# Attention and a mixture of experts in one kernel: a rewritten order on four engines, early ranks of two experts, and seven fill matmuls at the start

## The chip, the cores and the metric

The kernel runs on all 8 cores of one Trainium2 chip. Each core computes one half of the 128 output columns of one of the four batch entries. The metric is the device time of the slowest core, in microseconds (us), as a median over runs. The engines of a core are called PE (TensorE), DVE (VectorE), ACT (ScalarE), POOL (GpSimd) and SP (SyncE). A bank is one of the eight accumulation banks that PE writes and DVE and ACT read.

## What is computed

The reference, cut to what matters (S = 512 tokens, D = 128, 16 heads of 8, E = 8 experts of 512 inner columns, each taking its 128 best tokens):

```python
mod = (_silu(c) @ wmod).reshape(B, 6, 1, -1)
sa, ca, ga, sb, cb, gb = (mod[:, i] for i in range(6))
ga = (2 * (ga >= 0) - 1) * jnp.maximum(jnp.abs(ga), 0.25)      # gb likewise
h = _layernorm(x) * (1 + ca) + sa
q, k, v = heads(h @ Wq.T), heads(h @ Wk.T), heads(h @ Wv.T)
q, k = rope(q), rope(k)
probs = softmax(causal(q @ k.T * SCALE))
x = x + ga * ((probs @ v) @ Wo.T)
h = _layernorm(x) * (1 + cb) + sb
affinity = softmax(h @ gate_w.T)                                # per token over experts
gating, idx = top_k(affinity.T, 128)                            # per expert over tokens
x_in = h[idx]
y = (silu(x_in @ w_gate.T) * (x_in @ w_up.T)) @ w_down.T        # per expert
x = x + gb * scatter_add(idx, gating * y)
```

## The kernel before, in words

Every engine has its own program, written out by hand, in `build`; engines wait for each other by semaphores. For the eight banks a table `BANKS` says in which order which result uses which bank: `when_free` waits until the former user of the bank has been read, `when_full` until it has been written, `when_read` until this use has been read. The order of the calls in an engine's program is the order of its work.

Start. SP issues the loads. POOL builds the identities (L311 to L315). PE waits for the modulation weights, computes shift and scale of the first layer norm (`modulation`, L613), issues one fill (`warm_up`, L604, a bf16 product of the identity that nobody reads), turns the normalised x (L626), and after ACT has made h_t from that (L451) computes k, k_turned, q and q_turned for both halves of the tokens (L634). DVE rotates the first half (L1048 to L1059), ACT and POOL the second.

Attention. The work is cut into eleven units (`UNITS`): a tile t of 128 queries and one, two or four sets of heads; units 0 and 1 have two sets of tile 1, unit 2 has four sets of tile 0, units 3 to 6 have one set each of tile 2, units 7 to 10 of tile 3. Each unit passes through: `first_scores` on PE (products at L645, then mask products at L649 that add the causal mask), `take_maxima` on DVE (L1088, four reductions, one for each of four row groups), `turn_maxima` on PE (L700) and `place_maxima` on DVE (L1096), which puts the maximum into spare rows of the queries, `second_scores` on PE (L663, the scores transposed and with the maximum taken off), `exponentiate` on ACT (L487, four of them), `mask_unit` on POOL (L360), and `weigh` on PE (L722). All four row groups are issued in turn, so a block of scores needs all four of its banks nearly at once and fills them nearly at once:

```python
for n in range(5 * len(UNITS[u][1])):
    for i in range(RT):
        max_scores(u, i, n)
```

The units are handled in the order of their numbers. The gates and the second modulation (`finish("gates", 0)`, L738 to L741, read by `take_gates`, L1068 to L1073) come between the first weighing and unit 2's second scores.

Output tail, for three groups of token tiles (tiles 0 and 1, tile 2, tile 3): PE turns the heads, DVE divides by the row sums (`norm_output`), PE turns them back (`normed`), ACT copies, PE projects (`project`), DVE adds x and takes mean and variance (`add_residual`, `centre`, L1113 to L1127), PE turns the result (`centred`), ACT copies, PE computes the logits (`route`, L773), DVE and ACT make the affinity of the experts from them (`take_logits`, `soften`, `take_affinity`, L1136 to L1148). For the last group two fills go ahead of five of these steps (`finish_warm`). For the second half of the kernel POOL and ACT cut the normalised tokens into three bf16 parts (`normalise` to `second_rest`).

Experts. For an expert e PE spreads its affinities over all partitions (`spread_affinity`), DVE compares every token with every other in four passes of 512, 384, 256 and 128 columns (`rank_tokens`, L1204), PE sums up (`count`, L885), DVE makes ranks and one-hot rows (`place_tokens`, L1215, L1222), PE gathers the tokens (L899), ACT applies shift and scale, PE computes gate and up (L927, L939), then down (L953) and the scatter (L969). Ahead of the first count stand the turning of the core's own columns (`turn_halves`) and five fills. The loop over the experts in PE's program is:

```python
for e in range(E):
    gate(e)
    if e + 1 < E:
        count(e + 1)
    if e + 2 < E:
        spread_affinity(e + 2)
    up(e)
    ...
```

## Time and profile before

| what | value |
|---|---|
| time, median of 3 runs | 121.81 us (121.76 to 122.95) |
| the profiled execution's own time | 122.47 us |
| its span, first to last instruction, slowest core | 119.7 us |
| spans of the eight cores | 118.4 to 119.7 us |
| mean granted TensorE clock of the cores | 0.957 to 0.986 |

The span leaves out what lies before the first and behind the last instruction, 2.77 us here. A row of the timeline gives the start, the length, the engine, the line of the code, the output and input by the program's names, the shape and, in brackets, how long the engine had been idle before and what ended that. Matrix products of 32-bit numbers appear as two passes each, so a row can show twice the number of calls. The granted clock is a share of 2.4 GHz: 1.00 is 2.4 GHz, 0.50 is 1.2 GHz, and a value in between is a stretch that had both.

### The profile page before, as it was taken

How to read it: one execution, taken by the hardware profiler on the slowest of the kernel's cores; microseconds unless marked ns; L12 is line 12 of the kernel's file. 1: busy time of each engine (PE TensorE's matmuls, PEld its weight loads, DVE VectorE, ACT ScalarE, POOL GpSimd, SP SyncE). 2: the span in 40 equal slices, each digit the busy share in tenths (PEclk: the TensorE clock that was granted, in tenths of full speed). 3: DMA queues.
4: the chain of work that ended last, by engine and by line, in shares of the span. 5: the costliest groups of instructions: out<-in, count | busy, mean ns of one | idle time of the engine just before them, and what ended most of it. 6: DMA issues, size and time to landing. Idle time of an engine off the chain costs nothing.

```text
span 119.7 us, 4145 instructions; the slowest of 8 cores (118.4 to 119.7 us)
## 1 busy us (share of the span) xinstructions
PE 104.3 (87%) x1686; PEld 83.5 (70%) x1686; DVE 76.0 (63%) x261; ACT 53.2 (44%) x122; POOL 35.6 (30%) x88
## 2 busy tenths in 40 slices
PE   0489989998999989899996754999999999999981
PEld 0358779776677568678883422479898998999960
DVE  5846499763775297597213443694988978879331
ACT  4533761660616543562987327114423333333320
POOL 6230496232093102204354446000023033033120
PEclk9999999999859999999999996569999999999999
DMA  3892000046206553634500000000000000000001
GB/s 98 140 257 75 0 5 5 3 149 173 121 5 214 158 140 151 227 83 165 198 5 5 0 0 0 0 0 5 0 3 5 0 0 5 0 0 5 0 0 47
DMA packets 2610, 7.34 MB, mean 61 GB/s; under 512 B 416, under 2 KB 928, under 8 KB 2592
## 3 DMA queue, kind: packets, MB, share of 16 engines
q1 hardware_dynamic: 2448, 7.07, 20.0%
q8 instruction: 13, 0.21, 0.7%
q14 instruction: 5, 0.04, 0.1%
q10 hardware_dynamic: 144, 0.01, 0.1%
HBM read 6.95 MB, written 0.13 MB: 59 GB/s over the span
## 4 chain that ended last, share of the span: by engine, by line
PE 72%; DVE 15%; ACT 6%; issue 4%; POOL 1%; DVEq 0%; ACTq 0%
PE bank L645 9%; PE bank L663 9%; PE bank L722 8%; PE bank L939 7%; PE bank L927 6%; PE bank L634 5%; PE bank L899 5%; DVE maxima L1088 4%; PE bank L649 4%; PE bank L604 3%; PE bank L953 3%; ACT probs L487 3%; PE bank L969 3%; PE bank L885 2%; DVE beats L1204 2%
## 5 line engine op out<-in xcount | busy, mean ns | idle before, releaser
L1088 DVE TENSOR_REDUCE maxima<-bank 128x1 f32<-128x384 f32 (+3 forms) x44 | 25.6, 636 | 9.4 <-PE bank L649 9.4
L487 ACT ACTIVATE probs<-bank 128x512 f32<-128x512 f32 (+1 forms) x44 | 21.0, 565 | 13.4 <-PE bank L663 13.4
L360 POOL TENSOR_SCALAR_AFFINE_SELECT probs<-probs 128x512 f32<-128x512 f32 x16 | 9.9, 635 | 32.5 <-ACT probs L487 32.5
L645 PE MATMUL bank<-k_sets,q_pairs 32*128 32x256 f32 (+3 forms) x128 | 17.1, 466 | 0.2
L1204 DVE SCALAR_TENSOR_TENSOR beats<-bank,affinity,later 128x512 bf16<-128x512 f32 (+3 forms) x32 | 15.7, 547 | 1.4 <-PE bank L860 1.4
L663 PE MATMUL bank<-q_pairs,k_sets 32*128 32x128 f32 x320 | 13.0, 285 | 1.3 <-DVE q_pairs L1096 0.7
L663 PEld LDWEIGHTS bank<-q_pairs,k_sets 32*128 32x128 f32 x320 | 10.8, 186 | 2.8 <-DVE q_pairs L1096 1.1
L722 PE MATMUL bank<-probs,v_sb 128*32 128x128 f32 x320 | 11.5, 290 | 0.9 <-ACT probs L487 0.9
L645 PEld LDWEIGHTS bank<-k_sets,q_pairs 32*128 32x128 f32 x128 | 8.5, 184 | 3.3 <-DVE maxima L1088 1.2
L577 ACT ACTIVATE x_exp<-bank,modulate 128x128 f32<-128x128 f32 x8 | 3.7, 457 | 16.0 <-PE bank L899 16.0
L432 POOL CAST y_parts<-y 128x64 bf16<-128x64 f32 x7 | 1.7, 236 | 30.2 <-DVE y L1250 30.2
L722 PEld LDWEIGHTS bank<-probs,v_sb 128*32 128x32 f32 x320 | 8.7, 115 | 2.1 <-issue 1.3
L927 PE MATMUL bank<-x_exp,weights 128*128 128x128 f32 x64 | 9.2, 287 | 0.0
L939 PE MATMUL bank<-x_exp,weights 128*128 128x128 f32 x64 | 9.1, 286 | 0.0
L649 PEld LDWEIGHTS bank<-bits_sb 32*128 32x128 bf16 x256 | 6.9, 94 | 3.1 <-issue 2.3
L939 PEld LDWEIGHTS bank<-x_exp,weights 128*128 128x128 f32 x64 | 7.8, 191 | 1.4 <-issue 1.4
L649 PE MATMUL bank<-bits_sb 32*128 32x64 bf16 (+3 forms) x256 | 8.4, 199 | 0.0
L1241 DVE TENSOR_TENSOR inner<-bank,silu 128x512 f32<-128x512 f32 (+1 forms) x9 | 5.7, 633 | 4.2 <-PE bank L939 4.1
L927 PEld LDWEIGHTS bank<-x_exp,weights 128*128 128x128 f32 x64 | 7.7, 191 | 0.5
L594 ACT ACTIVATE silu<-bank 128x512 f32<-128x512 f32 (+1 forms) x9 | 4.9, 550 | 6.8 <-PE bank L927 6.8
L604 PE MATMUL bank<-ident_b 128*128 128x512 bf16 x16 | 6.0, 475 | 2.0 <-DVE o_norm L1106 0.6
L899 PE MATMUL bank<-onehot,xn_parts 128*128 128x128 bf16 x96 | 7.1, 226 | 0.1
(140 smaller groups left out, 167.8 us busy)
## 6 DMA issues: line engine op xcount, KB each, us to landing
weights<-in_expert_w SPq DMA_DIRECT2D x8, 640.0 KB, 4.6
rope_sb<-in_rope SPq DMA_DIRECT2D x2, 256.0 KB, 6.5
x_sb<-in_x SPq DMA_DIRECT2D x1, 256.0 KB, 2.7
attn_sb<-in_attn_w SPq DMA_DIRECT2D x1, 256.0 KB, 5.3
wmod_sb<-in_wmod SPq DMA_DIRECT2D x1, 256.0 KB, 6.6
wmod_sb<-in_wmod SPq DMA_DIRECT2D x1, 128.0 KB, 2.9
attn_sb<-in_attn_w SPq DMA_DIRECT2D x1, 128.0 KB, 6.3
out_x<-result SPq DMA_DIRECT2D x1, 128.0 KB, 1.7
```

The lines of the kernel that those rows point to most:

```text
L360: last = pool.affine_select(out=w, in_=w, compare_op=ALU.is_ge, fill=0.0, base=0, pattern=[[0, RT], [1, 128]], channel_multiplier=-1)
L487: act.activation(probs[:, u % 4, i, 0:width(u)], bank[:, bank_of("exp", u, i), 0:width(u)], ACT.Exp, scale=SCALE).then_inc(free[bank_of("e ...
L604: pe.matmul(bank[:, k, :], ident_b[:, :], ident_b[:, :].unsqueeze(1).to_broadcast([128, T, 128]), start=True, stop=True)
L645: last = pe.matmul(at[:, n, :], q_pairs[rt, j // 2, t * 128:(t + 1) * 128], k_sets[rt, j, 0:128 * (t + 1)], start=(n == 0), stop=False)
L649: last = pe.matmul(at[:, slot, 128 * t + 32 * c:128 * (t + 1)], shifted[rt, 96 - 32 * c:224 - 32 * c], causal[rt, 0:128 - 32 * c], start=F ...
L663: last = pe.matmul(at[:, slot, kt * 128:(kt + 1) * 128], k_sets[rt, j, kt * 128:(kt + 1) * 128], q_pairs[rt, j // 2, t * 128:(t + 1) * 128 ...
L722: last = pe.matmul(bank[rows(i), k, column:column + 128], v_sb[:, kt, SETS * i + j, :], probs[:, u % 4, i, at:at + 128], start=(u == WEIGH ...
L899: last = pe.matmul(bank[:, 2, 0:SLOTS], xn_parts[:, t, n, :], onehot[:, e % 2, t, :], start=(t == 0 and n == 0), stop=(t == T - 1 and n == ...
L927: last = pe.matmul(tiles_of(to)[:, k, :], weights[:, e, k * 128:(k + 1) * 128], x_exp[:, e % 2, :], start=True, stop=True)
L939: last = pe.matmul(tiles_of(to)[:, k, :], weights[:, e, INNER + k * 128:INNER + (k + 1) * 128], x_exp[:, e % 2, :], start=True, stop=True)
L1088: dve.tensor_reduce(to, scores, AX.X, ALU.max).then_inc(free[bank_of("max", u, i)], 1)
L1204: last = dve.scalar_tensor_tensor(out=beats[:, e % 2, t, 0:width], in0=bank[:, 0, t * 128:S], scalar=affinity[:, t, e:e + 1], in1=later[:, ...
```

## The change

The change does four things.

- Fills. `WARM_UP` goes from (0, 1, 5) to (7, 1): seven fills in front of the modulation. The fills ahead of the last group's steps and of the first count are arranged anew: two, one, one and three by `keep_warm`, behind or between the steps, and two ahead of the first count.
- Order. The calls in the programs of PE, DVE, ACT and POOL stand in another order, and the table of banks is another. Unit 4 and 5 are scored before 3, unit 10 before 8; the second half's queries are projected behind unit 0's first scores; the gates come ahead of unit 0's second scores. POOL masks unit 10 row group by row group.
- Mask products. A unit's sets are masked by one product over all its sets in place of one for each.
- Early ranks. For experts 0 and 1 the affinities of the first three tiles are spread and compared as soon as they exist (`spread_early`, `rank_early`); when the fourth tile's are there, `rank_rest` takes what is left, and `count` adds the column sums of `losers`. The one-hot rows are released one tile at a time, and the gather waits for each. `turn_parts` moves behind the first gating sum and waits for expert 1's comparisons, since it uses their bank.

The diff, cut to its core (a line of the table of banks stands for the table):

```diff
-WARM_UP = (0, 1, 5)
+WARM_UP = (7, 1)
+
+EARLY = 2
+SPREAD_IN = (0, 7)
+LAST_IN = (5, 4)
...
-    modulation:0=0 xn:0=1 xn:1=2 k:0=3 k_turned:0=4 q:0=5 q_turned:0=6 k:1=7
+    modulation:0=3 xn:0=7 xn:1=2 k:0=0 k_turned:0=4 q:0=5 q_turned:0=6 k:1=1
...
-                    slot, c = divmod(n - steps, RT)
-                    last = pe.matmul(at[:, slot, 128 * t + 32 * c:128 * (t + 1)],
-                                     shifted[rt, 96 - 32 * c:224 - 32 * c], causal[rt, 0:128 - 32 * c],
-                                     start=False, stop=(n == 5 * steps - 1))
+                    c = n - steps
+                    last = pe.matmul(at[:, :, 128 * t + 32 * c:128 * (t + 1)], shifted[rt, 96 - 32 * c:224 - 32 * c],
+                                     causal[rt, 0:128 - 32 * c].unsqueeze(1).to_broadcast([ROWS, steps, 128 - 32 * c]),
+                                     start=False, stop=(c == RT - 1))
...
+            def spread_early(e):
+
+                k = SPREAD_IN[e]
+                when_free(pe, "spread", e)
+                pe.wait_ge(aff_ready, 2)
+                for t in range(T - 1):
+                    last = pe.transpose(tiles_of(k)[:, t, :], affinity[:, t, e:e + 1].to_broadcast([128, 128]), ident[:, :])
+                last.then_inc(early_spread, 1)
...
+            def keep_warm(n):
+
+                when_free(pe, "idle", 0)
+                warm_up(n, bank_of("idle", 0))
...
             first_scores(0)
-            project_values()
+            project(1, 1, "q_turned")
+            project(1, 0, "q")
...
             first_scores(1)
+            first_scores(2)
             turn_maxima(0, 0)
-            first_scores(2)
+            finish("gates", 0)
             second_scores(0, 0)
+            project_values()
...
-            finish_warm(2, "heads", 2)
-            finish("centred", 1)
-            finish_warm(2, "normed", 2)
             finish("route", 1)
-            finish_warm(2, "project", 2)
-            finish_warm(2, "centred", 2)
-            finish_warm(2, "route", 2)
...
+            finish("heads", 2)
+            keep_warm(2)
+            finish("normed", 2)
+            keep_warm(1)
+            finish("project", 2)
+            spread_early(0)
+            spread_early(1)
+            finish("centred", 2)
+            keep_warm(1)
+            finish("route", 2)
+            turn_halves()
+            keep_warm(3)
...
             spread_affinity(0)
-            turn_halves()
-            warm_up(WARM_UP[2], 3)
+            spread_affinity(1)
+            warm_up(2, 3)
             count(0)
-            spread_affinity(1)
             gather(0)
...
+            def rank_early(e, t):
+
+                if t == 0:
+                    dve.wait_ge(early_spread, e + 1)
+                    dve.wait_ge(consts, 4)
+                width = S - 128 - t * 128
+                last = dve.scalar_tensor_tensor(out=beats[:, e % 2, t, 0:width], in0=bank[:, SPREAD_IN[e], t * 128:S - 128],
+                                                scalar=affinity[:, t, e:e + 1], in1=later[:, 0:width],
+                                                op0=ALU.is_le, op1=ALU.mult, accum_out=beaten[:, e, t:t + 1])
...
+            def rank_rest(e):
+
+                of = SPREAD_IN[e]
+                dve.wait_ge(aff_ready, 3)
+                dve.tensor_scalar(losers[:, e, :], bank[:, of, 0:S - 128], affinity[:, T - 1, e:e + 1], None,
+                                  ALU.is_lt, ALU.add, accum_out=below[:, e:e + 1]).then_inc(early_below, 1)
+                dve.wait_ge(aff_spread, e + 1)
+                dve.scalar_tensor_tensor(out=beats[:, e % 2, T - 1, 0:128], in0=bank[:, LAST_IN[e], 0:128],
+                                         scalar=affinity[:, T - 1, e:e + 1], in1=later[:, 0:128],
+                                         op0=ALU.is_le, op1=ALU.mult, accum_out=beaten[:, e, T - 1:T]).then_inc(beats_ready, 1)
```

How the order differs, at three places. The start of PE's program (bank<-ident_b is a fill, sc,wmod_sb the modulation, ident,xn the transposes, h_t,attn_sb the projections, k_sets,q_pairs and bits_sb first scores and masks); before:

```order
L613 MATMUL bank<-sc,wmod_sb 128x1 x2
L604 MATMUL bank<-ident_b 128x512
L626 MATMUL bank<-ident,xn 128x128 x4
L634 MATMUL bank<-h_t,attn_sb 128x256 x8
L645 MATMUL bank<-k_sets,q_pairs 128x256 x8
L649 MATMUL bank<-bits_sb 128x128 x4
```

With the change, the same place of PE's program:

```order
L651 MATMUL bank<-ident_b 128x512 x7
L660 MATMUL bank<-sc,wmod_sb 128x1 x2
L651 MATMUL bank<-ident_b 128x512
L673 MATMUL bank<-ident,xn 128x128 x4
L680 MATMUL bank<-h_t,attn_sb 128x256 x6
L700 MATMUL bank<-k_sets,q_pairs 128x256 x8
L704 MATMUL bank<-bits_sb 128x2x128 x4
L704 MATMUL bank<-bits_sb 128x2x96 x4
L704 MATMUL bank<-bits_sb 128x2x64 x4
L704 MATMUL bank<-bits_sb 128x2x32 x4
L680 MATMUL bank<-h_t,attn_sb 128x256 x2
```

Seven fills have come to the front, two of the eight projections stand behind the first unit's scores, and the masks cover two sets each.

Next, PE around unit 2 (128x128 x16 of k_sets,q_pairs are its first scores); before, from unit 0's turned maxima (ident,maxima) on, the sixteen rows of masks left out:

```order
L700 MATMUL bank<-ident,maxima 128x128
L645 MATMUL bank<-k_sets,q_pairs 128x128 x16
...
L663 MATMUL bank<-q_pairs,k_sets 128x128 x16
L700 MATMUL bank<-ident,maxima 128x128
L645 MATMUL bank<-k_sets,q_pairs 128x384 x4
```

With the change, the same stretch of PE's program (the row of wmod_sb,sc and the two of sc,wmod_sb are the gates and the second modulation, attn_sb,h_t the values):

```order
L700 MATMUL bank<-k_sets,q_pairs 128x128 x16
L704 MATMUL bank<-bits_sb 128x512 x4
L704 MATMUL bank<-bits_sb 128x4x96 x4
L704 MATMUL bank<-bits_sb 128x4x64 x4
L704 MATMUL bank<-bits_sb 128x4x32 x4
L755 MATMUL bank<-ident,maxima 128x128
L802 MATMUL bank<-wmod_sb,sc 128x128
L805 MATMUL bank<-sc,wmod_sb 64x1 x2
L660 MATMUL bank<-sc,wmod_sb 128x1 x2
L718 MATMUL bank<-q_pairs,k_sets 128x128 x16
L742 MATMUL bank<-attn_sb,h_t 128x128 x4
L755 MATMUL bank<-ident,maxima 128x128
```

Unit 2's first scores have moved ahead of unit 0's turned maxima, the gates and the values to the two sides of unit 0's second scores.

Last, DVE from the last x_centred to expert 0's one-hot rows; before:

```order
L1127 TENSOR_SCALAR x_centred<-x,moments 128x128
L1136 SCALAR_TENSOR_TENSOR logits<-bank,rstd,logit_shift 128x8
L1141 TENSOR_REDUCE soft<-logits 128x1
L1146 RECIPROCAL soft<-soft 128x1
L1148 TENSOR_TENSOR affinity<-soft 128x8
L1204 SCALAR_TENSOR_TENSOR beats,beaten<-bank,affinity,later 128x512
L1204 SCALAR_TENSOR_TENSOR beats,beaten<-bank,affinity,later 128x384
L1204 SCALAR_TENSOR_TENSOR beats,beaten<-bank,affinity,later 128x256
L1204 SCALAR_TENSOR_TENSOR beats,beaten<-bank,affinity,later 128x128
L1212 TENSOR_TENSOR fixed<-small_sb,beaten 128x4
L1215 TENSOR_TENSOR rank<-bank,fixed 128x4
L1222 TENSOR_SCALAR onehot<-bits_sb,rank 128x128 x4
```

With the change, DVE from behind the last x_centred and variance to expert 0's last comparison:

```order
L1240 SCALAR_TENSOR_TENSOR beats,beaten<-bank,affinity,later 128x384
L1240 SCALAR_TENSOR_TENSOR beats,beaten<-bank,affinity,later 128x256
L1240 SCALAR_TENSOR_TENSOR beats,beaten<-bank,affinity,later 128x128
L1246 TENSOR_TENSOR fixed<-small_sb,beaten 128x3
L1215 SCALAR_TENSOR_TENSOR logits<-bank,rstd,logit_shift 128x8
L1220 TENSOR_REDUCE soft<-logits 128x1
L1240 SCALAR_TENSOR_TENSOR beats,beaten<-bank,affinity,later 128x384
L1240 SCALAR_TENSOR_TENSOR beats,beaten<-bank,affinity,later 128x256
L1225 RECIPROCAL soft<-soft 128x1
L1227 TENSOR_TENSOR affinity<-soft 128x8
L1240 SCALAR_TENSOR_TENSOR beats,beaten<-bank,affinity,later 128x128
L1246 TENSOR_TENSOR fixed<-small_sb,beaten 128x3
```

Three passes of expert 0 stand ahead of the last logits and two of expert 1 ahead of the last affinity; behind these twelve rows follow one 384-wide and one 128-wide pass for expert 0, then its ranks.

## Rows read from the trace of the kernel before

**Rows 1.** Page, its first line and the busy times of part 1.

```profile
span 119.7 us, 4145 instructions; the slowest of 8 cores (118.4 to 119.7 us)
...
PE 104.3 (87%) x1686; PEld 83.5 (70%) x1686; DVE 76.0 (63%) x261; ACT 53.2 (44%) x122; POOL 35.6 (30%) x88
```

**Rows 2.** Timeline of the start: start us, us, engine, line, what [idle before <-releaser].

```profile
1.62 0.29 POOL L315 TENSOR_SCALAR_AFFINE_SELECT ident<-ident 128x128 f32<-128x128 f32 x1
...
4.24 0.99 PE L613 MATMUL bank<-sc,wmod_sb 128*128 128x1 f32 x4 [4.24 <-DMA wmod_sb<-in_wmod]
...
5.09 0.59 PE L604 MATMUL bank<-ident_b 128*128 128x512 bf16 x1
...
7.95 5.46 PE L634 MATMUL bank<-h_t,attn_sb 128*128 128x256 f32 x16 [0.16 <-ACT h_t L451]
9.26 0.42 DVE L1048 TENSOR_TENSOR rotated<-bank,rope_sb 128x256 f32<-128x256 f32 x1 [1.99 <-PE bank L634]
...
11.73 0.42 DVE L1048 TENSOR_TENSOR rotated<-bank,rope_sb 128x256 f32<-128x256 f32 x1 [0.40 <-PE bank L634]
...
13.35 1.15 PE L645 MATMUL bank<-k_sets,q_pairs 32*128 32x256 f32 x16
```

**Rows 3.** Windows of core 1: us, each engine's busy time, then PEclk (granted clock).

```profile
8.00:9.00 1.00, 1.00 (x3) 0.82 (x4) 0.00 (x0) 0.40 (x1) 0.00 (x0) 1.00 0.84 312
32.00:34.00 2.00, 2.00 (x31) 1.19 (x27) 0.76 (x3) 1.01 (x3) 0.83 (x2) 0.51 0.00 0
76.00:80.00 4.00, 3.92 (x31) 2.46 (x29) 2.70 (x13) 0.00 (x1) 0.00 (x0) 0.52 0.00 0
```

**Rows 4.** Timeline of the attention stage: scores, reductions, exponentials, weighing.

```profile
19.14 0.87 PE L649 MATMUL bank<-bits_sb 32*128 32x64 bf16 x57
...
29.96 1.15 PE L663 MATMUL bank<-q_pairs,k_sets 32*128 32x128 f32 x26 [0.62 <-DVE gate_floor L1071]
...
37.29 1.95 DVE L1088 TENSOR_REDUCE maxima<-bank 128x1 f32<-128x384 f32 x4 [1.80 <-PE bank L649]
...
42.40 1.88 DVE L1088 TENSOR_REDUCE maxima<-bank 128x1 f32<-128x512 f32 x3
...
43.37 1.66 PE L645 MATMUL bank<-k_sets,q_pairs 32*128 32x512 f32 x6
43.62 1.64 ACT L487 ACTIVATE probs<-bank 128x384 f32<-128x384 f32 x4 [2.23 <-PE bank L663]
...
45.53 1.52 PE L722 MATMUL bank<-probs,v_sb 128*32 128x128 f32 x48
...
48.17 1.14 PE L645 MATMUL bank<-k_sets,q_pairs 32*128 32x512 f32 x8
...
50.52 1.17 PE L663 MATMUL bank<-q_pairs,k_sets 32*128 32x128 f32 x32 [0.33 <-DVE q_pairs L1096]
```

**Rows 5.** Timeline from the last weighing to the first expert's up projection.

```profile
64.17 1.13 PE L722 MATMUL bank<-probs,v_sb 128*32 128x128 f32 x32 [0.72 <-ACT probs L487]
...
70.17 0.28 DVE L1127 TENSOR_SCALAR x_centred<-x,moments 128x128 f32<-128x128 f32 x1
...
73.09 0.17 DVE L1148 TENSOR_TENSOR affinity<-soft 128x8 f32<-128x8 f32 x1
...
74.62 0.75 DVE L1204 SCALAR_TENSOR_TENSOR beats<-bank,affinity,later 128x512 bf16<-128x512 f32 x1 [1.37 <-PE bank L860]
...
75.30 0.61 DVE L1204 SCALAR_TENSOR_TENSOR beats<-bank,affinity,later 128x384 bf16<-128x384 f32 x1
75.39 2.34 PE L604 MATMUL bank<-ident_b 128*128 128x512 bf16 x5
...
77.52 0.45 PE L885 MATMUL bank<-ones_b,beats 128*128 128x1 bf16 x10
...
79.00 1.21 PE L899 MATMUL bank<-onehot,xn_parts 128*128 128x128 bf16 x12
...
82.46 1.16 PE L939 MATMUL bank<-x_exp,weights 128*128 128x128 f32 x8
```

More of the change, by code:

```diff
@@ L82 @@
-    max:10:0=6 max:10:1=4 max:10:2=3 max:10:3=7 out:4=2 centred:0=6 exp:8:0=5 exp:8:1=1
-    exp:8:2=0 exp:8:3=4 turn:6=7 heads:1=3 out:5=6 exp:9:0=1 exp:9:1=3 exp:9:2=5
-    exp:9:3=7 normed:1=1 route:0=4 exp:10:0=3 exp:10:1=0 exp:10:2=2 exp:10:3=5 out:6=1
-    project:1=3 heads:2=1 centred:1=3 normed:2=1 route:1=3 project:2=1 centred:2=1 route:2=1
+    modulation:0=3 xn:0=7 xn:1=2 k:0=0 k_turned:0=4 q:0=5 q_turned:0=6 k:1=1
+    k_turned:1=3 max:0:0=5 max:0:1=6 max:0:2=0 max:0:3=4 q_turned:1=1 q:1=3 max:1:0=5
@@ new lines @@
+    exp:4:0=2 exp:4:1=7 exp:4:2=0 exp:4:3=4 heads:0=6 turn:4=3 out:3=2 max:8:0=3
+    max:8:1=0 max:8:2=4 max:8:3=1 normed:0=3 exp:6:0=5 exp:6:1=6 exp:6:2=7 exp:6:3=2
+    project:0=3 turn:5=1 exp:5:0=6 exp:5:1=5 exp:5:2=4 exp:5:3=0 max:9:0=2 max:9:1=1
+    max:9:2=7 max:9:3=3 shift:0=5 centred:0=4 exp:7:0=0 exp:7:1=6 exp:7:2=2 exp:7:3=5
+    out:4=1 route:0=0 exp:8:0=6 exp:8:1=3 exp:8:2=7 exp:8:3=4 turn:6=5 exp:9:0=5
+    exp:9:1=6 exp:9:2=2 exp:9:3=3 heads:1=1 out:5=7 normed:1=1 exp:10:0=6 exp:10:1=5
@@ L86 @@
+    exp:10:2=4 exp:10:3=0 project:1=1 out:6=5 centred:1=0 route:1=0 heads:2=5 idle:0=3
+    normed:2=5 project:2=5 spread:0=0 spread:1=7 centred:2=5 route:2=5 halves:0=4
 """
@@ L97, in bank_uses @@
             uses[name] = (k, total[k])
-            total[k] += 1
+            if name[0] not in ("idle", "spread"):
+                total[k] += 1
     return uses, total
@@ new lines, in mask_unit @@
+            def mask_unit(u, first=0, end=RT):
+                t, sets = UNITS[u]
+                if u == N_UNITS - 1:
+                    for i in range(first, end):
+                        when_read(pool, "exp", u, i)
+                        w = probs[:, u % 4, i, 128 * t:128 * t + 128]
+                        last = pool.affine_select(out=w, in_=w, compare_op=ALU.is_ge, fill=0.0, base=0,
+                                                  pattern=[[1, 128]], channel_multiplier=-1)
+                    if end == RT:
+                        last.then_inc(masked, 1)
+                    return
@@ L627, in _, with project @@
                 last.then_inc(full[bank_of("xn", half)], 1)
-            pe.wait_ge(in_qk, 16)
-            for half, columns in enumerate(HALVES):
-                when_read(pe, "xn", half)
-                for m, name in ((2, "k"), (3, "k_turned"), (0, "q"), (1, "q_turned")):
-                    when_free(pe, name, half)
-                    pe.matmul(bank[:, bank_of(name, half), 0:S // 2], attn_sb[:, m, :], h_t[:, columns],
-                              start=True, stop=True).then_inc(full[bank_of(name, half)], 1)
+            def project(half, m, name):
+                when_read(pe, "xn", half)
+                when_free(pe, name, half)
+                pe.matmul(bank[:, bank_of(name, half), 0:S // 2], attn_sb[:, m, :], h_t[:, HALVES[half]],
+                          start=True, stop=True).then_inc(full[bank_of(name, half)], 1)
+            pe.wait_ge(in_qk, 16)
+            project(0, 2, "k")
+            project(0, 3, "k_turned")
+            project(0, 0, "q")
+            project(0, 1, "q_turned")
+            project(1, 2, "k")
+            project(1, 3, "k_turned")
             def max_scores(u, i, n):
@@ new lines, in _ @@
+            keep_warm(2)
[9 more added lines that the diff above has]
+            keep_warm(3)
+            def spread_affinity(e):
+                if e < EARLY:
+                    last = pe.transpose(bank[:, LAST_IN[e], 0:128],
+                                        affinity[:, T - 1, e:e + 1].to_broadcast([128, 128]), ident[:, :])
```

386 lines of the change are left out of this document (213 added, 173 removed).

## The prediction, made before the changed kernel was run

> **What bounds the kernel now.** I read the page first. TensorE (PE) is busy for 104.3 us of a span of 119.7 us on the slowest core, VectorE (DVE) for 76.0 [rows 1]. So PE is the engine to follow, and the question is where it waits or runs slowly. Then I read the timeline in three stages, and the windows for the granted clock.
>
> The start, up to the first scores at 13.35: the eight matmuls of the first half's projections (k, k_turned, q, q_turned) set it. DVE takes k at 9.26 and q_turned only at 11.73, after idling for PE [rows 2], so a projection (two passes of PE) took (11.73 - 9.26) / 3 = 0.82 us. All sixteen passes end at 7.95 + 5.46 = 13.41; the last eight therefore took about 13.41 - 11.6 = 1.8, or 0.45 a projection. That is the step from 1.2 to 2.4 GHz in the middle of the stretch, although the granted clock already reads 1.00 there [rows 3]; no change of it had been recorded by then, so at the start I trust the durations.
>
> The attention stage, from 13.35 to the end of the last weighing at 64.17 + 1.13 = 65.30 [rows 2, 5], lasts 51.95 us. PE waits here for banks that DVE frees: the first scores of unit 8 are issued from 43.37, the last reduction of unit 7 ends at 42.40 + 1.88 = 44.28, and the weighing behind those scores starts at 45.53, 1.25 after it; undisturbed the same block takes about 1.28 (1.14 for the products, then the end of the masks) [rows 4]. So a block of first scores starts when DVE has freed its last bank, plus 0.1 to 0.15. The gates stand in front of unit 2's second scores: PE idles and continues at 29.96, released by gate_floor [rows 4]. At 32 to 34 the clock is granted at 0.51, which is 1.2 GHz [rows 3].
>
> The tail, from 65.30 to the first up projection at 82.46, takes 17.16 us [rows 5]. Last x_centred ends at 70.45 (call it C), last affinity at 73.26 = C + 2.81, the count of expert 0 starts at 77.52 although its comparisons, started at 74.62, end near 76.6: five fills, 2.34 us together at half clock (0.52), stand in between [rows 3, 5]. After 82.46 comes a loop over the experts that the change leaves as it is.
>
> **The change, part by part.**
>
> *Seven fills in front of the modulation.* PE has nothing to do before 4.24 [rows 2]. A fill at half clock costs 2.34 / 5 = 0.47 [rows 5]; seven from 1.91 (the identity is finished at 1.62 + 0.29 [rows 2]) end at about 5.2, so the modulation slips by 1.0 to about 6.2. Its cover is the wait for xn: the transposes and h_t lie before 7.95, and DVE reads the modulation only between its second and third xn. I cost this slip at nothing; without the cover it would cost up to 1.0. If the clock is up by 7.95, the four projections take 4 x 0.45 = 1.8 instead of 3.3, and DVE becomes the limit: four rotations and two sums of 0.42 and two query masks, about 3.2 us from 8.8 (7.95 + 0.45, and the 0.4 that lay between k's second pass and DVE before). First scores then start at 12.1, a gain of 1.25. If it is not up, the gain is 0 or -0.1. The kernel ends with its slowest core; I take 0.65, between the two.
>
> *The rows that tell whether the fills suffice* are the single fill of 0.59 at 5.09 and PE's work from 4.24 to 7.95, after which the projections still ran at 1.2 GHz [rows 2]: that work was followed by projections at half clock, and no row of before shows seven fills in its place. The Trainium skill (TensorE: Matmul & The Clock Gate, Part 1: The HAM clock gate) says that the chip's watch over TensorE's activity runs on its own beat and does not begin anew with a program, so that the moment of the rise differs from run to run. By that rule one of eight cores can still project at half clock, which is the first rival below; the sum with it has 0 in place of 0.65.
>
> *The attention stage in the new order.* Work removed: the mask matmuls of the three multi-set units go from 128 to 48. Unit 2's 57 took 0.87 [rows 4]; with the same columns in a quarter of the instructions between 0.2 and 0.87 is left, I take 0.5, and 0.1 less for each of units 0 and 1. I walked the new order block by block with the rows' durations: first scores 1.3 (two sets), 1.85 (unit 2), 1.1 (others); second scores 1.17 for 32 passes and three quarters of it for 24; weighing 1.0 for 32 passes (1.52 for 48); reductions 1.95 or 2.5 a unit (three take 1.88); exponentials 1.64 or 2.07 (= 1.64 x 512 / 384, less the fixed part) [rows 4]; and 0.1 to 0.15 for each hand-over. From a start at 12.1, the blocks where PE waits are:
> unit 2's first scores, for unit 0's reductions, 16.1 to 18.1; unit 4's, for unit 0's exponentials, to 23.7; second scores of 1, for the copy of the values, to 25.0; first scores of 5, for unit 4's reductions, to 26.95; of 3, for unit 5's, to 29.25; of 6, for unit 3's, to 32.1; of 7 to 34.55; of 10, for unit 7's reductions, to 38.15; of 8, for unit 4's exponentials, to 42.2; second scores of 6 to 44.4, of 5 to 46.3; first scores of 9 to 47.4; second scores of 7 to 49.6, of 8 to 52.0, of 9 to 54.4, of 10 to 57.35; then the projection of group 1 and the last three weighings with a transpose between, to 61.05.
> That is 48.95 us against 51.95: a gain of 3.0. The gates no longer stall PE (their maximum falls into the projection of the values), unit 2 is scored early and unit 10 before unit 8, so the reductions run ahead. DVE has some 31 us of work in the 34 from its first reduction to unit 9's last one: this is tight. If DVE slips, the gain falls to 0; if the masks cost their lower bound and hand-overs are shorter, it rises to 4.0.
>
> *The output tail.* Before, four pairs of fills start at the very event for which the work behind them waits (heads, normed, project, route of group 2). A pair at full clock is half of 2 x 0.47 [rows 5], 0.47: four are 1.9. Now the fills follow the work and lie in the wait for DVE or ACT; the variance is computed behind x_centred, 0.15 more. Bounds 0.8 and 2.0; I take 1.5, so C is at 61.05 + 3.65 = 64.7.
>
> *Early ranks.* On DVE three passes of expert 0 (about 1.25: 0.54 from 75.30 on the row of 384, then 0.4 and 0.3) stand in front of the last logits, and two of expert 1 in front of the last affinity. The affinity comes at C + 3.5 in place of C + 2.8: 0.65 later. But what follows is short: the last early pass and its subtraction 0.6, losers (384 wide, 0.55 by the row of 384 in rows 5; a cheaper operation could take 0.4, a dearer 0.75), one 128-wide pass 0.4. Count at C + 5.3 against C + 7.07; with the one-hots released one at a time the gather starts at C + 6.3 against C + 8.55 [rows 5]. Then turn_parts waits for expert 1's comparisons, in front of the first gate: 0.5 lost again. The up projection starts at C + 9.8 against C + 12.0: a gain of 2.3 with the clock up. Fewer fills stand here than before, and before it was at 0.52 anyway; at half clock gather (1.21) and count (0.45) give back half of 1.66 less than before would [rows 3, 5]: 0.7 off, 1.6 left.
>
> *Sum:* 0.65 + 3.0 + 1.5 + 1.6 = 6.75 us. The profiled execution took 122.47 us, 2.77 more than its span, and lies 0.66 above the median of 121.81. 122.47 - 6.75 = 115.7 for such an execution, 115.1 for the median.
>
> **The rivals.**
> 1. *The fills do not help the slowest core.* For it: no row shows that the clock rises before the projections. Against: PE has about three more microseconds of matmuls before them. Time: 115.1 + 0.65 + 0.1 = 115.8.
> 2. *DVE bounds the new order.* For it: 31 of 34 us. Against: the same rule gave the end of unit 8's block within 0.1. The attention gain goes to 0: 118.1.
> 3. *Slower: TensorE is left at half clock in the attention stage.* Place: the waits of units 2, 4, 5 and 3, from 16 to 31 us; before, waits of this kind from 28.9 on came ahead of the drop at 32 [rows 3, 4]. A stretch at half clock costs at most half its length, so it must undo 6.75 and add 1.2: it decides from about 16 us at 1.2 GHz on, and gives 123.1 or more. Against: before, PE idled longer here and it fell once.
>
> **How the numbers follow.** Forecast 0.55 (its own range 113.3 to 116.6), rival 1 0.18, rival 2 0.20, rival 3 0.07. About 1% (1.2 us) is what a measurement of this kernel can tell from no change. A quarter of rival 2 (if the tail also gives little) ends within 1%: faster 0.88, same 0.05, slower 0.07. Low end: every term at its better bound, 1.25 + 4.0 + 2.0 + 2.3 = 9.55, of which I allow 9.3: 112.5. High end: start 0, attention 0, tail 0.8 + 1.6 = 2.4, rounded to 119.2.
>
> **What would show it.** Right: first scores at about 12.1 on most cores and projections at 0.45 each; last weighing ending near 61; x_centred 3.7 later; the gather at C + 6.3; up projection near 75; then 37.2 us as before. Wrong: projections at 0.82 (fills); a reduction row that ends each block of first scores with PE idle over 0.5 in most of them (rival 2); granted clock at 0.5 through 16 to 40 us (rival 3); the loop of the experts longer than 37.2 (a cause that I did not see).

## The result, and the profile after

The changed kernel takes 117.53 us (median of 4 runs, 116.68 to 118.46), the kernel before 122.22 in the runs beside it: the ratio is 0.9588, with a 95% interval of 0.9487 to 0.9688. It is faster, by 4.7 us; 6.75 were forecast, so the forecast of 115.1 was 2.4 too low. 117.53 lies inside the range given (112.5 to 119.2) and outside the forecast's own one (113.3 to 116.6). The profiled execution took 118.03 us. (Ratios and their intervals leave disturbed runs out; medians are over all runs.)

The page of the slowest core after, its first line and part 1, answers to [rows 1]:

```profile
span 116.2 us, 3988 instructions; the slowest of 8 cores (110.0 to 116.2 us)
...
PE 103.9 (89%) x1607; PEld 83.1 (72%) x1607; DVE 76.8 (66%) x267; ACT 53.5 (46%) x122; POOL 35.6 (31%) x90
```

PE has 79 instructions less and is busy for nearly as long as before (104.3), in a span that is 3.5 shorter. The first thing to see is the spread: 110.0 to 116.2, where before had 118.4 to 119.7. The view of the cores, after:

```profile
core 0: 110.0 us, clock 1.000
core 1: 114.8 us, clock 0.955
...
core 5: 112.8 us, clock 0.997
...
core 7: 116.2 us, clock 0.955
```

One core does the whole program 6 us faster than another. Comparing core 7 with core 0, and with core 1 before, shows where the gain is and where it went.

*Start.* Timeline of PE after, core 7 in the first fence and core 0 in the second, in answer to [rows 2]:

```profile
1.97 3.17 PE L651 MATMUL bank<-ident_b 128*128 128x512 bf16 x7 [1.97 <-POOL ident L326]
4.93 0.85 PE L660 MATMUL bank<-sc,wmod_sb 128*128 128x1 f32 x4
...
7.96 3.91 PE L680 MATMUL bank<-h_t,attn_sb 128*128 128x256 f32 x12 [0.16 <-ACT h_t L486]
12.84 1.15 PE L700 MATMUL bank<-k_sets,q_pairs 32*128 32x256 f32 x16 [0.97 <-DVE q_pairs L1138]
```

```profile
7.82 2.83 PE L680 MATMUL bank<-h_t,attn_sb 128*128 128x256 f32 x12 [0.16 <-ACT h_t L486]
11.76 1.15 PE L700 MATMUL bank<-k_sets,q_pairs 32*128 32x256 f32 x16 [1.11 <-DVE q_pairs L1138]
```

The twelve passes take 2.83 at 2.4 GHz and 3.91 where the clock rises within them (a pass takes 0.63 us there up to 10.2, and 0.38 behind it). Five cores start their first scores at 11.75 to 11.99, the other three at 12.84, 13.01 and 13.70. Core 4, at 13.01, had its clock up early and lost it again: it is granted 0.52 from 9 to 12. Before it was 13.28 to 14.30.

*End of the attention stage.* Timeline of PE after, core 7, in the weighings (L777) that end the stage:

```profile
56.77 1.07 PE L777 MATMUL bank<-probs,v_sb 128*32 128x128 f32 x29
...
59.74 1.28 PE L777 MATMUL bank<-probs,v_sb 128*32 128x128 f32 x35 [1.90 <-issue]
...
61.21 1.85 PE L777 MATMUL bank<-probs,v_sb 128*32 128x128 f32 x32
```

PE stands still for 1.90 in the middle of its weighings, and no instruction releases it: "issue" means that nothing in the profile was being waited for. Seven of the eight cores have this wait, of 0.6 to 2.4 us; the kernel before has none on any core. Then the weighing of unit 10 takes 1.85 in place of 1.08: the clock has fallen.

*Clock.* Windows after, the first three of core 7, the last of core 0 (the column behind the brackets of POOL is the granted clock), in answer to [rows 3]:

```profile
58.00:60.00 2.00, 0.26 (x8) 0.26 (x12) 0.10 (x2) 1.12 (x6) 1.06 (x3) 1.00 0.00 0
60.00:65.00 5.00, 5.00 (x75) 3.44 (x68) 1.10 (x7) 1.79 (x7) 0.00 (x0) 0.66 0.02 3
...
75.00:80.00 5.00, 5.00 (x34) 4.42 (x34) 1.37 (x7) 1.08 (x2) 0.00 (x0) 0.50 0.01 3
```

```profile
75.00:80.00 5.00, 4.94 (x77) 4.39 (x74) 4.37 (x18) 1.83 (x4) 1.08 (x4) 1.00 0.02 5
```

From 75 to 80 core 7 issues 34 instructions at 0.50 (1.2 GHz), and core 0, which is 4.4 us further in its program by then, issues 77 at 1.00.

*Tail.* Timeline after, core 7, in answer to [rows 5]:

```profile
67.06 0.29 DVE L1205 TENSOR_SCALAR x_centred<-x,moments 128x128 f32<-128x128 f32 x1
...
70.76 0.40 PE L932 MATMUL bank<-ident,affinity 128*128 128x128 f32 x2 [1.23 <-DVE affinity L1227]
...
71.96 0.18 PE L960 MATMUL bank<-ones_b,beats 128*128 128x1 bf16 x1 [0.36 <-DVE beats L1256]
...
73.19 0.83 PE L977 MATMUL bank<-onehot,xn_parts 128*128 128x128 bf16 x12 [0.82 <-DVE onehot L1339]
...
74.80 1.91 PE L1007 MATMUL bank<-x_exp,weights 128*128 128x128 f32 x8
...
77.42 2.08 PE L1019 MATMUL bank<-x_exp,weights 128*128 128x128 f32 x8
```

The waits of 1.23, 0.36 and 0.82 are the places that the fills leave open. From the gate on (74.80) the same eight passes take 1.91 and 2.08 where core 0 needs 1.16.

The slowest core's span in the two profiled executions, part by part (ends read from such rows; C is the end of the last x_centred):

| part | before, core 1 | after, core 7 | gain | forecast gain | after, core 0 |
|---|---|---|---|---|---|
| to the first scores | 13.35 | 12.84 | 0.51 | 0.65 | 11.76 |
| to the end of the last weighing | 51.95 | 50.22 | 1.73 | 3.0 | 48.07 |
| to C | 5.15 | 4.29 | 0.86 | 1.5 | 4.06 |
| to the first up projection | 12.01 | 10.07 | 1.94 | 1.6 | 9.09 |
| to the end | 37.24 | 38.78 | -1.54 | 0 | 37.02 |
| span | 119.7 | 116.2 | 3.50 | 6.75 | 110.0 |

So three losses were to be explained: the wait at "issue", the clock after it and in the tail, and a start that some cores gain and others don't. Core 0 has only 0.8 of the first and nothing of the rest.

### The profile page after: what moved, and what is told of

Read it like the earlier page. It is cut to its first block and busy times, and to the rows that moved or that the text cites. A ratio compares the mean times of both kernels' runs of the same rounds, so it can differ in the third digit from the quotient of the medians.

```text
span 116.2 us, 3988 instructions; the slowest of 8 cores (110.0 to 116.2 us)
## 1 busy us (share of the span) xinstructions
PE 103.9 (89%) x1607; PEld 83.1 (72%) x1607; DVE 76.8 (66%) x267; ACT 53.5 (46%) x122; POOL 35.6 (31%) x90
## 5 line engine op out<-in xcount | busy, mean ns | idle before, releaser
L516 ACT ACTIVATE probs<-bank 128x512 f32<-128x512 f32 (+1 forms) x44 | 21.4, 566 | 11.4 <-PE bank L718 11.4
L389 POOL TENSOR_SCALAR_AFFINE_SELECT probs<-probs 128x512 f32<-128x512 f32 x15 | 9.3, 635 | 20.0 <-ACT probs L516 19.4
L700 PE MATMUL bank<-k_sets,q_pairs 32*128 32x256 f32 (+3 forms) x128 | 14.4, 461 | 1.1 <-DVE q_pairs L1138 1.0
L777 PE MATMUL bank<-probs,v_sb 128*32 128x128 f32 x320 | 12.0, 289 | 1.9 <-issue 1.9
L1315 DVE SCALAR_TENSOR_TENSOR beats<-bank,affinity,later 128x512 bf16<-128x512 f32 (+3 forms) x24 | 11.7, 543 | 0.0
L777 PEld LDWEIGHTS bank<-probs,v_sb 128*32 128x32 f32 x320 | 8.8, 114 | 3.3 <-issue 2.3
L1019 PE MATMUL bank<-x_exp,weights 128*128 128x128 f32 x64 | 10.1, 305 | 0.0
L1007 PE MATMUL bank<-x_exp,weights 128*128 128x128 f32 x64 | 10.0, 304 | 0.0
L700 PEld LDWEIGHTS bank<-k_sets,q_pairs 32*128 32x128 f32 x128 | 7.2, 184 | 3.5 <-issue 2.2
L1019 PEld LDWEIGHTS bank<-x_exp,weights 128*128 128x128 f32 x64 | 8.6, 208 | 1.6 <-issue 1.6
L1007 PEld LDWEIGHTS bank<-x_exp,weights 128*128 128x128 f32 x64 | 8.4, 205 | 0.6
L651 PE MATMUL bank<-ident_b 128*128 128x512 bf16 x17 | 6.9, 521 | 2.0 <-POOL ident L326 2.0
L704 PEld LDWEIGHTS bank<-bits_sb 32*128 32x128 bf16 x176 | 5.8, 93 | 2.8 <-issue 1.7
L977 PEld LDWEIGHTS bank<-onehot,xn_parts 128*128 128x128 bf16 x96 | 6.6, 104 | 1.0 <-POOL xn_parts L417 0.9
```

The source lines that it names most:

```text
L389: last = pool.affine_select(out=w, in_=w, compare_op=ALU.is_ge, fill=0.0, base=0, pattern=[[0, RT], [1, 128]], channel_multiplier=-1)
L516: act.activation(probs[:, u % 4, i, 0:width(u)], bank[:, bank_of("exp", u, i), 0:width(u)], ACT.Exp, scale=SCALE).then_inc(free[bank_of("e ...
L651: pe.matmul(bank[:, k, :], ident_b[:, :], ident_b[:, :].unsqueeze(1).to_broadcast([128, T, 128]), start=True, stop=True)
L700: last = pe.matmul(at[:, n, :], q_pairs[rt, j // 2, t * 128:(t + 1) * 128], k_sets[rt, j, 0:128 * (t + 1)], start=(n == 0), stop=False)
L704: last = pe.matmul(at[:, :, 128 * t + 32 * c:128 * (t + 1)], shifted[rt, 96 - 32 * c:224 - 32 * c], causal[rt, 0:128 - 32 * c].unsqueeze(1 ...
L777: last = pe.matmul(bank[rows(i), k, column:column + 128], v_sb[:, kt, SETS * i + j, :], probs[:, u % 4, i, at:at + 128], start=(u == WEIGH ...
```

## The experiments

**The wait in front of unit 9's weighing.** While it lasts, what has just ended? The queues of the DMA engines on core 7 after, from 50 to 56 in the first fence and from 57 to 58 in the second (packets, MB, share of 16 engines):

```profile
q1 hardware_dynamic: 325, 1.52, 88.2%
```

```profile
q1 hardware_dynamic: 33, 0.14, 33.4%
q8 instruction: 1, 0.02, 5.8%
```

The expert weights, which SP requests one by one behind the masks, fill the engines from 50 to 57, because the new order masks units 5 to 7 close together (they end at 47.3, 49.2 and 50.7 on core 1, against 46.1, 50.8 and 54.6 before). Just behind them one packet of an instruction queue moves. So the theory was: PE's own instructions come by DMA and are held up by the weights. Two kernels move the weights, one to each side.

Earlier:

```diff
-                sp.wait_ge(masked, e + 1)
+                sp.wait_ge(masked, (1, 2, 2, 3, 3, 4, 5, 5)[e])
```

> The changed kernel with the expert weights requested earlier: the eight requests lie at masks 1, 2, 2, 3, 3, 4, 5, 5 (about 23.5 to 39 us) in place of one behind each of the first eight masks (23.5 to 50.7, the last three close together). My theory: TensorE's wait of 0 to 2.4 us in front of the weighing of unit 9 (57 to 59 us), which no instruction released, is its own instructions being fetched behind that burst of weights; with the burst gone it is under 0.8 us on every core, the half clock that follows it on cores 1 and 7 at 60 to 65 goes, and the time is 0.5 to 2 us less than 117.5. Rival: the wait belongs to the place in the program and stays at 0.6 to 2.4 us, time unchanged. A third: it moves forward to a place beside the earlier requests.

It took 120.5 us, 0.9724 of before (0.9653 to 0.9796), against 0.9588; the two intervals overlap a little, so it is not shown to be slower. The wait at unit 9 is gone on all cores, and on four of them a new one stands beside the new requests. Timeline of PE, core 1 of this run, and two of its windows behind it (granted clock, share of the DMA engines and GB/s at the end):

```profile
35.90 0.50 PE L718 MATMUL bank<-q_pairs,k_sets 32*128 32x128 f32 x8 [0.78 <-issue]
...
44.42 1.14 PE L700 MATMUL bank<-k_sets,q_pairs 32*128 32x512 f32 x1 [1.79 <-issue]
```

```profile
40.00:44.00 4.00, 2.59 (x35) 1.24 (x33) 2.40 (x6) 1.37 (x4) 1.34 (x3) 1.00 0.94 310
44.00:46.00 2.00, 1.58 (x14) 0.57 (x15) 0.00 (x0) 0.00 (x0) 0.00 (x0) 0.63 0.87 197
```

The weights keep the DMA engines 94% busy from 40 to 44, PE waits, and the clock is at 1.2 GHz for most of the time from 44 to 51. This was the third expectation; the first one, that the time falls, missed. The four cores without such a wait do the attention stage in 46.9 to 47.2; the best core of the changed kernel that has one takes 48.0.

Later:

```diff
-                sp.wait_ge(masked, e + 1)
+                sp.wait_ge(*((masked, e + 1) if e < 5 else (gathered, e - 4)))
```

> The changed kernel with the weights of experts 5 to 7 requested after the gather of experts 0, 1 and 2 (about 70 to 80 us) in place of 47 to 51. My theory, that the burst of weights holds up TensorE's instructions: the wait in front of the weighing of unit 9 is under 0.8 us on every core, as with early requests; the time is 0.5 to 2 us less than 117.5 unless a wait of the same kind appears beside the new place, at 70 to 80. Rival, that the wait belongs to the program: it stays at 0.6 to 2.4 us and the time is unchanged.

It took 116.2 us, 0.9471 (0.9426 to 0.9516); alone this is at the edge of what can be told from 0.9588. What PE waits for from 13.9 to 64 us on core 1, after in the first fence and here in the second:

```profile
PE bank L777 <- issue: 2.4, 1, 2.4
```

```profile
PE bank L718 <- issue: 0.2, 1, 0.2
```

On five cores no such wait is left, on three one of 0.2, at another line. The attention stage takes 46.8 to 48.3, the slowest core's 50.2 is gone, and no wait of the kind appears at 70 to 80. That the wait goes where the weights go is shown by these two runs.

The packets say more. Core 7 starts its first scores at 12.84 in both kernels. In the changed one the packet of queue 8 shown above starts at 57.4, behind the weights; with late weights the packet of the same number, the seventh behind the first scores, starts at 52.7, where nothing else moves (queues of core 7 with late weights, 52 to 53):

```profile
q8 instruction: 1, 0.02, 6.4%
```

At 5.8% of 16 engines in 1 us the late packet takes 0.93, so it ends at 58.3, and PE goes on at 59.74, 1.4 later. On the seven cores with the wait PE goes on 1.3 to 1.6 after the end of that packet, which ends 44.1 or more after the core's first scores; on core 6, which has no wait, it ends at 43.5. And of the waits at "issue" of 0.2 or more between 14 and 100 us, in all fourteen traces, 54 in number, every one ends 1.2 to 1.6 after the end of a packet of 16 KB of this queue; the new waits with early weights, at 36 and 44, are among them. So PE waits for these packets, and the weights make them late. Which engine's instructions a packet carries the profile does not name; that they are PE's own is read from this timing.

The Trainium skill (Runtime: NRT & Kernel Launch, Instruction fetch mechanics) says that an engine's instructions are fetched by DMA in blocks of 16 KiB while it executes, at a cost that is mostly hidden. The trace agrees with the block (13 packets of queue 8 carry 0.21 MB on core 7) and differs on the cost: beside weights it was 0.6 to 2.4 us here.

**The fills in front of the modulation.** The changed kernel without them (`WARM_UP = (0, 1)`):

> The changed kernel with no fills in front of the modulation. My theory: the fills raise the clock before the projections on about half of the cores, and not on the slowest one every time. Without them first scores start near 13.3 to 13.7 on all cores (11.75 to 13.7 with them), the projections take 0.82 again, and the time is 0.3 to 1.0 us above the changed kernel's 117.5. Rival: the fills decide nothing for the slowest core (its loss comes later, from half clock in the tail): first scores later by about 1.3 on the warm cores, time within 0.3 us of 117.5.

116.52 us, 0.9511 (0.9474 to 0.9547): not slower than with them. First scores start at 12.85 to 13.41 on all cores. My theory fell, and the slowest core loses nothing. The same with the weights late:

> The kernel with late weights and no fills in front of the modulation. Theory one, from the run without front fills: the front fills are worth nothing to the slowest core; first scores at 12.85 to 13.4, time within 0.5 us of the 116.2 with them. Rival: once the waits of the attention stage are gone, the start is on every core's path and their loss costs 0.3 to 1.2 us.

116.56 us, 0.9488 (0.9433 to 0.9542) against 0.9471: the same. And the other way round, the kernel before with the seven fills:

> The kernel before with seven fills and nothing else of the change. My theory: first scores start near 12 on some cores and at 13.5 on others, the rest is carried over unchanged, and since the slowest core is the one that counts the gain is 0 to 1.0 us, I expect 0.5 (121.7 against 122.2). Rival: what is gained at the start is lost in the attention stage, where DVE then sets the pace: no core's last weighing ends earlier, time unchanged.

123.13 us, 1.0011 (0.9966 to 1.0055): no gain. Both expectations had a part wrong. First scores start at 11.75 to 13.28, and three cores do end their weighings earlier (62.3 to 63.8 against 64.1 and more). But the clock falls to 0.50 at 29 to 31 on five cores, where before it fell on two, and they lose there what they had gained. Windows of core 4 of this run:

```profile
28.00:30.00 2.00, 1.64 (x28) 1.36 (x30) 1.97 (x6) 0.67 (x2) 0.00 (x0) 0.82 0.63 246
30.00:32.00 2.00, 2.00 (x25) 1.48 (x23) 0.48 (x2) 1.40 (x3) 0.45 (x1) 0.50 0.02 8
```

**The half clock in the tail.** With late weights it still came, at 68 to 73 on seven of eight cores; the eighth ended at 110.6. So the open places of the tail were filled, with ten more fills (the expectations below speak of twelve; the edit and the trace, 27 fills against 17, have ten):

```diff
             spread_early(1)
+            keep_warm(2)
             finish("centred", 2)
...
             turn_halves()
-            keep_warm(3)
+            keep_warm(7)
...
-            warm_up(2, 3)
+            warm_up(3, 3)
             count(0)
+            warm_up(3, 3)
             gather(0)
```

> The kernel with late weights (116.2) and twelve fills in the places where TensorE still waits in the tail: two more behind the early spreads, four more behind the halves, one more in front of the count and three between the count and the gather. With late weights, the clock fell to 0.50 at 68 to 73 on seven of eight cores, and the one without it ended at 110.6. My theory: waits of 0.7 to 1.2 us in the tail let the clock fall; filled, the granted clock stays at 1.00 on most cores, gather takes 0.83, the loop from the up projection 37.0, and the time is 113 to 114.5. Rival: the clock falls anyway, a little later, and the fills add up to 0.5 us to the path: 116.2 to 117.

113.3 us, 0.9215 (0.917 to 0.9261). The mean granted clock of the cores is 0.996 to 1.000; every core goes from C to the up projection in 9.08 to 9.10 and needs 36.97 to 37.17 from there. Windows of core 0, with late weights in the first fence and with the fills as well in the second:

```profile
70.00:75.00 5.00, 5.00 (x43) 4.35 (x41) 1.61 (x9) 2.17 (x4) 0.00 (x0) 0.50 0.42 134
75.00:80.00 5.00, 5.00 (x47) 4.77 (x47) 3.40 (x15) 1.02 (x3) 0.00 (x0) 0.57 0.05 6
```

```profile
70.00:75.00 5.00, 4.69 (x62) 4.28 (x63) 2.88 (x16) 2.02 (x4) 0.00 (x0) 1.00 0.40 134
75.00:80.00 5.00, 4.94 (x75) 4.38 (x72) 4.37 (x19) 1.72 (x4) 1.08 (x4) 1.00 0.40 136
```

From the last weighing to the gather the two take the same, 9.90 and 9.91. Then one runs at 1.2 GHz. The same fills with the weights where the change left them:

> The changed kernel with the twelve further fills in the tail and the weights requested where they were. If the two faults are separate: the clock stays at 1.00 from 68 on (loop 37.0), the wait in front of the weighing of unit 9 stays at 0.5 to 2.4 us, on some cores with half clock at 60 to 66, and the time is 114.3 to 115.5, between 113.3 (both mended) and 117.5. Rival: without the burst of weights gone the tail loses its clock too, in the half clock that begins at 60, and the fills bring under 1 us: over 116.5.

115.27 us, 0.9405 (0.9355 to 0.9454). The loop takes 36.96 to 37.15 on every core; the wait at unit 9 stays, on seven cores, at 0.6 to 1.4. The two faults are separate: from 0.9588, the tail fills give 1.8% (2.2 us), late weights 1.2% (1.4 us) and both 3.7% (4.6 us); the interval of the first number alone is 1.0% to either side, so whether the two add up exactly can't be told. With the tail filled, late weights are worth 1.9% (0.9405 to 0.9215), and that is clear of both intervals.

**The tail's order.** The fills back in front of the steps, as the kernel before has them:

```diff
-            finish("heads", 2)
-            keep_warm(2)
-            finish("normed", 2)
-            keep_warm(1)
-            finish("project", 2)
+            finish_warm(2, "heads", 2)
+            finish_warm(2, "normed", 2)
+            finish_warm(2, "project", 2)
...
-            finish("centred", 2)
-            keep_warm(1)
-            finish("route", 2)
+            finish_warm(2, "centred", 2)
+            finish_warm(2, "route", 2)
```

> The changed kernel with the fills of the output tail put where the kernel before had them: two in front of heads, normed, project, centred and route of the last group, behind the same waits as these. By my prediction's term (corrected by the trace: 1.08 us between the last weighing and the last x_centred) that stretch goes from 4.06 to about 5.0, and the time rises by 1 us. Rival: the fills in front keep the clock up through the tail and give back at the end what they cost: granted clock 1.00 on more cores from 66 to 80, time within 0.5 us of 117.5.

119.1 us, 0.9639 (0.9563 to 0.9715); by the time alone this can't be told from 0.9588. From the last weighing to C it takes 4.98 to 4.99 on every core, against 4.06. The clock fell at 70 to 73 on seven cores all the same. Timeline of PE, core 0:

```profile
64.60 0.61 PE L651 MATMUL bank<-ident_b 128*128 128x512 bf16 x2 [0.68 <-DVE o_norm L1188]
65.04 0.27 PE L822 MATMUL bank<-ident,o_norm 128*128 128x128 f32 x1
```

PE waits 0.68 for `o_norm` and then puts the two fills (0.44, from 64.60 to 65.04) ahead of what waited for it. The edit changes the number as well as the place: up to C there are six fills ahead of the steps where the changed kernel has three behind them.

**The early ranks.** Their transposes and passes put back behind the last affinity (on PE `spread_early` in front of each `spread_affinity`; on DVE the passes of `rank_early` in front of each `rank_rest`):

> The changed kernel with the early ranks of experts 0 and 1 put back behind the last affinity, on TensorE (the six transposes) and on VectorE (six passes); the other instructions are the same. By my prediction's term the early ranks are worth 2.3 us from the last x_centred to the first up projection at full clock, less half a microsecond that the affinity comes later: 9.1 becomes 11 to 11.5 on a core at full clock, and the time 118.5 to 119.5. Rival: with one-hots released one at a time and a shorter comparison the order of the ranks matters little, 9.1 becomes 9.5 to 10, and the time stays within 1 us of 117.5.

121.55 us, 0.988 (0.9824 to 0.9937): 2.9% of the change's 4.1% is gone. From C to the up projection it takes 13.4 to 13.6, more than expected, and more than the 11.4 to 12.1 of before: expert 1's passes now stand between the first gather and the first gate, and the clock is at 0.50 on all cores from 78 to 80. So this run is an upper bound for the part.

**What is left of the spread.** Two more, from the kernel with late weights and tail fills. Without the fills in front of the modulation:

> The kernel with late weights and further tail fills (113.3), without the seven fills in front of the modulation. With nothing else disturbing the cores the start must show: first scores at 12.85 to 13.4 on all cores, against 11.76 to 13.35 with them. Theory one: the slowest core starts at 13.3 either way, so the time rises by under 0.4 us. Rival, my prediction's term: 0.65 us or more.

113.02 us, 0.923 (0.9192 to 0.9268) against 0.9215: the same. With the weights of experts 3 and 4 late as well (`e < 3`, `e - 2`):

> The kernel with late weights and further tail fills, with the weights of experts 3 and 4 also requested late: experts 3 to 7 behind the gather of experts 0 to 4. Theory: what is left of the spread in the attention stage (46.8 to 48.3 us between cores) is weights against instructions too; it becomes 46.8 on every core, and the time falls by 0.5 to 1 us to 112.3 to 112.8. Rival: the spread has another cause and the time stays at 113.3. Third: the loop of the experts then waits for weights and grows beyond 37.0.

112.87 us, 0.9225 (0.9189 to 0.9262): the same, and the attention stage still takes 46.8 to 48.0. The loop doesn't wait for weights (36.97 to 37.21). Both together:

> Late weights from expert 3 on, further tail fills, and no fills in front of the modulation. Theory: both changes keep the cores more alike; first scores at 12.85 to 13.4, the attention stage at 46.75 to 46.9 on all cores, then 4.06, 9.09 and 37.05, so the slowest core's span is 13.4 + 46.9 + 4.06 + 9.09 + 37.05 = 110.5 and the time, 1.8 us above the span, 112.3. Rival: the remaining spread of the attention stage (up to 0.5 us without front fills, 1.3 with them) is not the weights' and stays; the time is that of the run without front fills, 113.0.

112.68 us, 0.9218 (0.9174 to 0.9262). The cores, and with them the stage, are alike now:

```profile
core 0: 109.9 us, clock 1.000
...
core 3: 110.6 us, clock 1.000
...
core 7: 110.0 us, clock 0.999
```

The attention stage takes 46.76 to 46.80 on all eight, and the slowest span is 110.6, where 110.5 was expected; that execution took 112.36. The time can't be told from those of the other three kernels with late weights and tail fills (0.9215 to 0.923). Any of them beats both kernels: this one lies 7.8% below the kernel before, some 4.5 us below the changed one by the ratios.

## Why the prediction was right and where it was wrong

- *The start (0.65).* Wrong as a term: it is worth nothing. The core that ended last started 0.51 earlier, and that this lies near 0.65 is chance: without the fills the time is the same or shorter, in five pairs of kernels. The prediction took the middle between a core that gains 1.25 and one that gains nothing; the slowest core decides, and in every profiled execution with the fills some core started its first scores at 13.0 or later, by a late rise or, as core 4 of the changed kernel, by a clock that rose and fell again. That is rival 1, and its reason held. The Trainium skill (TensorE: Matmul & The Clock Gate, Part 1: The HAM clock gate) says that the watch over TensorE's activity does not restart with a program and that the moment of the rise differs from run to run. The trace agrees: with the same seven fills first scores start at 11.75 to 13.70 in one execution and at 12.84 to 13.47 in another.
- *The attention stage (3.0).* The walk of the blocks was right in its order and a little slow in each block. It had unit 2's first scores end at 18.1, unit 10's at 38.15, and unit 10's second scores at 57.35, from a start at 12.1; core 0 has 17.44, 36.38 and 55.07 from 11.76. Without disturbance the stage takes 46.76, not 48.95. DVE did not bound it (rival 2): on core 0 its reductions wait for PE nine times, 6.0 us in all, and PE's only listed wait from the first scores to 60 is the 0.79 at "issue". The 51.95 that the gain is counted from holds a stretch at half clock on core 1 (32 to 36); six of the eight cores of before take 50.5 to 50.6, so core for core the new order is worth 3.8, and 5.2 against core 1. What failed is what the walk left out: SP's requests for the weights, which the new order of the masks moves together, and the wait of PE that follows. That wait gives 0.6 to 2.4 back on seven cores, and two of them lose more in a stretch at 1.2 GHz behind it, so that the slowest core gains 1.73.
- *The output tail (1.5).* Mis-sized: 1.08 on six cores (5.14 to 4.06), 0.86 on core 7 and 0.38 on core 1, whose mean clock in it is 0.80 and 0.54. The run with the fills in front gives 0.93 of it to their place and number.
- *The early ranks (1.6).* About right on the slowest core, where the part is 1.94 (10.07). With the clock up the stretch takes 9.09, where 9.8 was forecast (a gain of 2.9 from 12.01; the 2.3 of the prediction is 2.2 by its own figures), and where the clock falls in it up to 11.05.
- *The loop of the experts (0).* Here the prediction failed by 1.54, more than in any other step. It saw that the clock could be at half in the tail and took 0.7 off for gather and count, but it let that stretch end ahead of the loop, as it does before (the clock is back at 1.00 at 80, before the first up projection at 82.46). With the early ranks the first gate and up come 5 us sooner, so a low clock of the same length (6.8 us on core 1 before and on core 7 after) lies on the loop's first products. With the tail filled the clock stays up and the loop takes 36.97 to 37.17, which shows the cause. The prediction named "the loop of the experts longer than 37.2" as a sign of a cause not seen, and that is what came.
- *Rival 3 (half clock at 16 to 31).* It did not come: the granted clock is 1.00 on all cores from 14 to 60 us.

In sum: direction and range held (the upper end should have been 119.4: 121.81 less 2.4). Of the 3.25 us by which the slowest core misses the sum, 1.54 is the loop, 1.27 the attention stage, 0.64 the tail, 0.14 the start, and the ranks give 0.34 back. Two edits that mend the two causes take the time from 117.5 to 113.3.

What stays open: why, with the fills in front and late weights, the attention stage still takes up to 48.3, 48.3 and 48.0 in three runs, and without the fills only up to 47.6, 47.2 and 46.8. Core 4 of the run with the fills and with the weights of experts 3 and 4 late as well loses 0.5 us at 34, around a wait of 0.23 at "issue" that ends 1.5 after a packet of queue 8, and 0.7 at 40, where the profile shows no idle time of PE; no run separates their cause. The worth of the merged mask products and of the order of the blocks was not measured apart from each other.

## What to carry over

When an order is rewritten, list what else hangs on its events: here a load that no step waits for moved with the masks, and its traffic stopped the engine that set the pace. Fills belonged into the waits and behind the work that was due, all the way to the point where the engine is busy by itself; ahead of that work two of them cost their own length, 0.44. With eight cores look at the spans core by core before anything else: the fastest core shows what the program can do, and the difference from the slowest names the faults.

## What the hardware showed that was not expected

- A burst of weight loads (88% of the DMA engines' time over 6 us) stops TensorE for 0.6 to 2.4 us on seven of eight cores, with nothing for it to wait on in the profile but a late packet of an instruction queue, 1.2 to 1.6 us before it goes on; loads of the same size at a share of 0.40, beside the loop of the experts from 70 to 85 us, don't.
- Some waits of that kind were followed within 2 us by a fall of the granted clock to 0.50 (2.43 and 1.90 us on cores 1 and 7 of the changed kernel; 1.79, 1.60 and 1.60 on cores 1, 5 and 6 with early weights) and others not (2.05 us on cores 1 and 3 without front fills, 1.61 on core 3 with early weights), so the length of the wait alone does not decide it. On core 7 this made the weighing of unit 10 another 0.77 longer (1.85 against 1.08).
- Cores that run the same program at the same time differ by up to 2 us in the start of their first scores, as TensorE's clock rises sooner or later, and by 6 us at the end; with the tail filled and the weights late the spans differ by 0.7 to 2.9 us.
